# Edge blocks of an adjacency build: eight written out per 32 destinations, then a counted loop of two

## The diff under test

The first eight blocks of every window are written out, each with its own buffer of one-hots and of weighted destinations, and the further blocks follow in a counted loop of two a turn, with two buffers more and semaphores of their own; the loop always has at least one turn. The ten buffers take the place of three and reach into the region of the weights, so the load of the first expert's weights now stands behind the barrier that ends the loop. VectorE shifts the source keys of the eight blocks by the window's offset in one small operation, and each one-hot then compares the node numbers with one number in place of a subtraction and a comparison with two; a block of the counted loop has its key shifted by itself. VectorE's loop over the windows is written out in pairs.

```diff
-OHB = 3
-NBE = NB + OHB - 1
+VISITS = 8
+OHB = 2
+NBE = NB + VISITS + OHB - 1
...
@@ buffers
-        ohs = [XNT[:, 640 * k:640 * k + 640].bitcast(BF16) for k in range(OHB)]
-        ohd = [XNT[:, 1920 + 64 * k:1984 + 64 * k].bitcast(BF16) for k in range(OHB)]
+        ohs = [a.bitcast(BF16) for a in
+               [XNT[:, 640 * k:640 * k + 640] for k in range(3)]
+               + [WREG[:, 640 * k:640 * k + 640] for k in range(4)]
+               + [WREG[:, EQ1 + 640 * k:EQ1 + 640 * k + 640] for k in range(3)]]
+        ohd = [XNT[:, 1920 + 64 * k:1984 + 64 * k].bitcast(BF16) for k in range(VISITS + OHB)]
+        keys = [small[:, 720 + VISITS * k:720 + VISITS * k + VISITS] for k in range(2)]
+        keyr = [small[:, 744 + k:745 + k] for k in range(OHB)]
...
+        summed = [XNT[:, 4544:4544 + 320], WREG[:, 2560:2560 + 320]]
...
+        def early_block(first, j):
+
+            return (first + j).with_bounds(min_val=0, max_val=NBE - 1)
...
@@ SyncE: behind the mixer's loads
             stage_barrier(sp, 0)
+            stage_barrier(sp, 1)
...
             hidden_weights(0, 0)
             output_weights(0, 0)
-            stage_barrier(sp, 1)
...
@@ GpSimd
-                begin, end, lower = window_bounds(pool, w)
+                begin, end, first, lower = window_bounds(pool, w)
+
+                def weighted(o, b):
+                    return pool.tensor_tensor(ohd[o].rearrange("p (q c) -> p q c", q=4),
+                                              eq32[:, ds(b * WIN, WIN)].unsqueeze(1).to_broadcast([P, 4, WIN]),
+                                              wparts[:, ds(b * 4, 4)].unsqueeze(2).to_broadcast([P, 4, WIN]),
+                                              ALU.mult)
+
+                for j in range(VISITS):
+                    pool.wait_ge(s_ohf, w * VISITS + (j + 1))
+                    weighted(j, early_block(first, j)).then_inc(s_odr, 1)
                 with pool.Fori(begin, end, OHB) as place:
                     for k in range(OHB):
...
+                        pool.wait_ge(s_rsf, place + (k + 1))
+                        weighted(VISITS + k, edge_block(place + k, lower)).then_inc(s_rdr, 1)
...
@@ VectorE
-            link(v.scalar_tensor_tensor(wend, wfirst, 1.0, wend, ALU.add, ALU.max))
+            link(v.scalar_tensor_tensor(wend, wfirst, float(VISITS + 1), wend, ALU.add, ALU.max))
...
-            with v.Fori(0, NW) as w:
-                begin, end, lower = window_bounds(v, w)
-                with v.Fori(begin, end, OHB) as place:
-                    for k in range(OHB):
-                        b = edge_block(place + k, lower)
-                        v.wait_ge(s_ohf, place + (k + 1))
-
-                        v.tensor_scalar(ohs[k], iw, srcw[:, ds(b, 1)], windows[:, ds(w, 1)],
-                                        ALU.subtract, ALU.is_equal).then_inc(s_ohr, 1)
+            with v.Fori(0, NW // 2) as pair:
+                for m in range(2):
+                    w = pair * 2 + m
+                    begin, end, first, lower = window_bounds(v, w)
+
+                    def shifted(out, b, n):
+
+                        return v.tensor_scalar(out, srcw[:, ds(b, n)], windows[:, ds(w, 1)], None, ALU.subtract)
+
+                    shifted(keys[m], early_block(first, 0), VISITS).then_inc(s_key, 1)
+                    v.wait_ge(s_key, w + 1)
+                    for j in range(VISITS):
+                        v.wait_ge(s_ohf, w * VISITS + (j + 1))
+                        v.tensor_scalar(ohs[j], iw, keys[m][:, j:j + 1], None, ALU.is_equal).then_inc(s_ohr, 1)
+                    with v.Fori(begin, end, OHB) as place:
+                        for k in range(OHB):
+                            shifted(keyr[k], edge_block(place + k, lower), 1).then_inc(s_keyr, 1)
+                            v.wait_ge(s_keyr, place + (k + 1))
+                            v.wait_ge(s_rsf, place + (k + 1))
+                            v.sem_inc(s_passed[1], 1)
+                            v.tensor_scalar(ohs[VISITS + k], iw, keyr[k], None, ALU.is_equal).then_inc(s_rsr, 1)
...
@@ TensorE
+                    def edge_products(o):
+                        for s in range(T):
+                            last = mm(PS[:, 1536 * k + P * s:1536 * k + P * s + P], ohs[o][:, P * s:P * s + P],
+                                      ohd[o], start=False, stop=False, skip_group_check=True)
+                        return last
+
+                    for o in range(VISITS):
+                        pe.wait_ge(s_ohr, w * VISITS + (o + 2))
+                        pe.wait_ge(s_odr, w * VISITS + (o + 1))
+                        edge_products(o).then_inc(s_ohf, 1)
                     with pe.Fori(begin, end, OHB) as place:
                         for o in range(OHB):
...
+                            pe.wait_ge(s_rsr, place + (o + 1))
+                            pe.wait_ge(s_rdr, place + (o + 1))
+                            edge_products(VISITS + o).then_inc(s_rsf, 1)
```

More of the change, by code:

```diff
@@ L29 @@
 NW = NP // WIN
-EQ0 = 2944
+EQ0 = 2880
 WSTEP = 2048
 assert NP <= WSTEP and WSTEP * NW < 1 << 24
-OHB = 3
-NBE = NB + OHB - 1
-NBV = NBE + OHB - 1
+VISITS = 8
+OHB = 2
+NBE = NB + VISITS + OHB - 1
+NBV = NBE
 TURNS = (NB + OHB - 1) // OHB
-FIRST_BITS, TURN_BITS = 9, 7
+FIRST_BITS, TURN_BITS = 9, 8
 assert NB <= 1 << FIRST_BITS and TURNS < 1 << TURN_BITS and TURNS * NW < 1 << 30 - FIRST_BITS - TURN_BITS
@@ L182, in gps_two_layers @@
         kneg = small[0:HR, 321:322]
-        ohs = [XNT[:, 640 * k:640 * k + 640].bitcast(BF16) for k in range(OHB)]
-        ohd = [XNT[:, 1920 + 64 * k:1984 + 64 * k].bitcast(BF16) for k in range(OHB)]
-        zero_b = XNT[:, 2112:2112 + 64].bitcast(BF16)
-        staged = XNT[:, 2176:2176 + 2 * 960]
-        summed = XNT[:, 4096:4096 + 2 * 320]
-        eq32 = WREG[:, EQ0:EQ0 + NBV * WIN // 2].bitcast(BF16)
+        eq32 = WREG[:, EQ0:EQ0 + NBV * WIN // 2].bitcast(BF16)
+        EQ1 = 10240 - 3 * 640
+        assert EQ0 + NBV * WIN // 2 <= 8192 <= EQ1 and 4 * 640 + 320 <= EQ0
+        ohs = [a.bitcast(BF16) for a in
[5 more added lines that the diff above has]
+        keyr = [small[:, 744 + k:745 + k] for k in range(OHB)]
+        zero_b = XNT[:, 2560:2560 + 64].bitcast(BF16)
+        staged = XNT[:, 2624:2624 + 2 * 960]
+        summed = [XNT[:, 4544:4544 + 320], WREG[:, 2560:2560 + 320]]
         EW = [WREG[:, 0:2048], WREG[:, 2048:4096]]
@@ L309, in gps_two_layers @@
         s_ohf = sem("one_hot_buffer_free")
+        s_key = sem("window_keys_ready")
+        s_keyr = sem("further_key_ready")
+        s_rsr = sem("further_sources_ready")
+        s_rdr = sem("further_destinations_ready")
+        s_rsf = sem("further_buffer_free")
         s_win = sem("window_summed")
@@ L397, in window_bounds @@
             end = held(engine, begin + turns * OHB, 1, NBE * NW)
-            lower = held(engine, begin - first, -NB, NBE * NW) if engine is not nc.tensor else None
-            return begin, end, lower
+            if engine is nc.tensor:
+                return begin, end, None, None
+            first = held(engine, first, 0, NB - 1)
+            return begin, end, first, held(engine, begin - first - VISITS, -NB - VISITS, NBE * NW)
         def held(engine, value, least, most):
@@ L500, in _ @@
             built(pool.iota(bdown, [[-1, NBP]], base=NB, channel_multiplier=0, allow_small_or_imprecise_dtypes=True))
-            built(pool.iota(bthird, [[OHB, NBP]], base=0, channel_multiplier=0, allow_small_or_imprecise_dtypes=True))
-            built(pool.iota(windows[:, :], [[-WSTEP, NW]], base=0, channel_multiplier=0, allow_small_or_imprecise_dtypes=True))
+            built(pool.iota(bthird, [[OHB, NBP]], base=VISITS, channel_multiplier=0, allow_small_or_imprecise_dtypes=True))
+            built(pool.iota(windows[:, :], [[WSTEP, NW]], base=0, channel_multiplier=0, allow_small_or_imprecise_dtypes=True))
             built(pool.iota(iota32[:, :], [[1, WIN]], base=0, channel_multiplier=0, allow_small_or_imprecise_dtypes=True))
@@ L519, in destinations @@
             def destinations(w):
-                begin, end, lower = window_bounds(pool, w)
+                begin, end, first, lower = window_bounds(pool, w)
[7 more added lines that the diff above has]
+                    weighted(j, early_block(first, j)).then_inc(s_odr, 1)
                 with pool.Fori(begin, end, OHB) as place:
                     for k in range(OHB):
-                        b = edge_block(place + k, lower)
[L525 to L529, removed]
+                        pool.wait_ge(s_rsf, place + (k + 1))
+                        weighted(VISITS + k, edge_block(place + k, lower)).then_inc(s_rdr, 1)
             def add_parts(w, k):
                 st = staged[:, 960 * k:960 * k + 960].rearrange("p (s q c) -> p s q c", s=T, q=3)
-                tmp = summed[:, 320 * k:320 * k + 320].rearrange("p (s c) -> p s c", s=T)
+                tmp = summed[k].rearrange("p (s c) -> p s c", s=T)
                 pool.wait_ge(s_stg, w + 1)
```

(5 more changed lines are left out.)

## The program it belongs to

```python
def _L0_gnn_ref(X, W, edge_src, edge_dst, edge_vals):
    Z = jnp.matmul(X, W)
    msg = Z[edge_src] * edge_vals[:, None]
    agg = jax.ops.segment_sum(msg, edge_dst, num_segments=X.shape[0])
    return jax.nn.relu(agg)
...
    xn = _layernorm(x, axis=-1)
    x = x + _L0_gnn_ref(xn, L0_gnn_W, src, dst, edge_weight) + _L0_mix_ref(...)[0]
    x = x + _L0_ffn_ref(_layernorm(x, axis=-1)[None], ...)[0]
    xn = _layernorm(x, axis=-1)
    x = x + _L1_gnn_ref(xn, edge_index, 1250, L1_gnn_alpha, L1_gnn_W, L1_gnn_b) + _L1_mix_ref(xn[None], ...)[0]
    x = x + _L1_ffn_ref(_layernorm(x, axis=-1)[None], ...)[0]
    return x
```

## Baseline

| | us |
|---|---|
| time, median of 3 runs | 2241.21 |
| lowest and highest run | 2235.34, 2242.0 |
| span of the profiled execution | 2257.9 |
| TensorE matmuls busy in it | 1887.0 (84%) |
| VectorE busy | 1250.5 (55%) |
| GpSimd busy | 919.7 (41%) |
| ScalarE busy | 463.9 (21%) |
| the adjacency loop, from 146 to 511 us of the span | 365.00 |

### One profiled run, no edit

One profiled execution on the slowest core, in us unless ns is written; L12 is line 12 of the kernel. 1 busy time (PEld: TensorE's weight loads), 2 busy tenths in 40 slices (PEclk: granted clock), 3 DMA queues, 4 the chain that ended last, 5 costly groups with the idle time before them and its releaser, 6 DMA issues.

```text
span 2257.9 us, 31130 instructions
## 1 busy us (share of the span) xinstructions
PE 1887.0 (84%) x8553; PEld 1021.3 (45%) x8554; DVE 1250.5 (55%) x3216; ACT 463.9 (21%) x1047; POOL 919.7 (41%) x1144
## 2 busy tenths in 40 slices
PE   5887777779879999999998877878787887878676
PEld 3347777764434444444446434334343343433222
DVE  4356767671343212560223676776867777777643
ACT  2101111110110110110313223223232332323222
POOL 1026667770200000000000266667666766667653
PEclk9978989999878999999999989889898998989877
DMA  3000000000000010100001399999999998999997
GB/s 132 0 20 0 0 0 0 0 0 0 19 10 19 19 37 28 71 23 0 0 0 57 150 345 362 344 359 359 349 355 341 389 359 338 367 358 370 306 235 171
DMA packets 108092, 355.28 MB, mean 157 GB/s; under 512 B 13837, under 2 KB 19341, under 8 KB 108027
## 3 DMA queue, kind: packets, MB, share of 16 engines
q0 software_dynamic: 91136, 327.72, 40.5%
q1 hardware_dynamic: 16890, 26.84, 3.4%
HBM read 351.95 MB, written 2.56 MB: 157 GB/s over the span
## 4 chain that ended last, share of the span: by engine, by line
PE 57%; POOL 12%; DMA 11%; issue 10%; DVE 5%; POOLq 3%; ACT 2%; DVEq 1%; ACTq 0%
PE PS L1527 13%; DMA ARENA<-in_L_ffn_w_dram,WREG 11%; POOL ARENA L575 8%; PE PS L1311 7%; PE PS L1386 6%; PE PS L1348 6%; PE PS L1323 4%; PE PS L1420 4%; POOL XNT L526 2%; POOL XNT L535 2%; DVE ARENA L1133 2%; PE PS L1486 2%; PE PS L1239 2%; PE PS L1440 2%; PE PS L1408 2%
## 5 line engine op out<-in xcount | busy, mean ns | idle before, releaser
L575 POOL DMA_INDIRECT ARENA<-in_L_ffn_w_dram,WREG x640 | 641.5, 1002 | 641.8 <-issue 498.0
L1527 PE MATMUL PS<-ARENA 128*128 128x512 f32 x1280 | 661.9, 677 | 215.8 <-ACT ARENA L713 215.7
L1133 DVE CUSTOM_DVE_ANT_0 ARENA<-ARENA 128x512 f32<-128x512 f32 x640 | 422.8, 690 | 249.4 <-DMA ARENA<-in_L_ffn_w_dram,WREG 233.1
L1527 PEld LDWEIGHTS PS<-ARENA 128*128 128x128 f32 x1280 | 271.1, 218 | 575.3 <-ACT ARENA L713 317.7
L713 ACT ACTIVATE ARENA<-ident,WREG 128x128 f32<-128x128 f32 x640 | 230.9, 396 | 661.9 <-DVE WREG L1137 411.7
L907 DVE TENSOR_SCALAR XNT<-iota,edgef,windows 128x1280 bf16<-128x1280 int16 x384 | 252.5, 707 | 108.9 <-PE PS L1311 105.6
L1311 PE MATMUL PS<-XNT 128*128 128x128 bf16 x3840 | 264.5, 232 | 41.9 <-POOL XNT L526 39.6
L526 POOL TENSOR_TENSOR XNT<-WREG,wparts 128x128 bf16 x384 | 181.9, 483 | 239.2 <-issue 186.5
L1311 PEld LDWEIGHTS PS<-XNT 128*128 128x128 bf16 x3840 | 242.2, 105 | 64.3 <-POOL XNT L526 46.9
L971 DVE SCALAR_TENSOR_TENSOR X<-PS,WREG,X 128x512 f32<-128x512 f32 x70 | 52.6, 751 | 173.4 <-PE PS L1386 173.4
L1348 PE MATMUL PS<-XNT,WREG 128*128 128x512 f32 (+1 forms) x384 | 144.9, 536 | 0.0
(11 more groups left out here) (308 smaller groups left out, 1589.5 us busy)
## 6 DMA issues: line engine op xcount, KB each, us to landing
ARENA<-in_L_ffn_w_dram,WREG POOLq DMA_INDIRECT x640, 6.2
WREG<-in_L_ffn_W_dram SPq DMA_DIRECT2D x16, 512.0 KB, 3.6
WREG<-in_L_mix_w_qkv_T_dram SPq DMA_DIRECT2D x1, 3072.0 KB, 10.3
X<-in_x_dram SPq DMA_DIRECT2D x1, 2560.0 KB, 10.5
out_dram<-X SPq DMA_DIRECT2D x9, 256.0 KB
WREG<-in_L_ffn_Wq_dram SPq DMA_DIRECT2D x1, 2048.0 KB, 9.6
WREG<-in_L_gnn_W_dram SPq DMA_DIRECT2D x1, 1024.0 KB
WREG<-in_L_mix_W_in_dram SPq DMA_DIRECT2D x1, 1024.0 KB
```

The source lines that it names most:

```text
L575: pool.indirect_dma_start(slot[g % SLOTS][0:rows, :], None, d["L1_ffn_w"], bass.IndirectOffsetOnAxis(ap=rowid[k][0:rows, g:g + 1], axis=0) ...
L1133: last = v.tensor_tensor_reduce(out=down, in0=xcur[k], in1=down, scale=1.0, scalar=0.0, op0=ALU.mult, op1=ALU.add, accum_out=inner[:, g:g ...
L1527: last = mm(bank(6 + k), diag[g % 4], slot[g % SLOTS][:, D:2 * D], start=g == 0, stop=g == GPT - 1)
```

## Measured

Run time stayed within half a per cent, up by 0.39%.

The changed kernel takes 2257.13 us (median of 20 runs) against 2251.72 us for the kernel before in the same 20 turns: a ratio of 1.0039, 95% interval 1.0023 to 1.0056. The change makes the kernel slower, by 5 to 13 us; the two medians lie 5.4 us apart.

A forecast was written before the change was run, and what follows sets the result against it. TensorE was taken to set the pace of the 365 us adjacency loop, with waits for GpSimd to remove: -35 + 11 = -24 us, less 2 us for key shifts, giving 2219 us, range 2188 to 2244 us.

The forecast's parts named there:

- VectorE was no limit: Adjacency loop of the kernel before: VectorE waits 105.6 us for TensorE, so it does not set the pace.
- new key shifts at the starts of windows: VectorE's key shifts at window starts: 2 us taken off the saving of 24 us.
- The blocks grew from 384 to 400: Adjacency loop: every window has at least ten blocks, so 400 in place of 384, 160 more matmuls.
- TensorE's 39.6 us of waits for GpSimd: TensorE's waits for weighted destinations, laid to having only three buffers; with ten, about 35 of 39.6 us should go.
- 11 us of matmuls added: TensorE in the adjacency loop: 160 more matmuls at 69.8 ns each cost 11 us.
- The idle time ahead of its opening matmuls: TensorE's issue gap at window starts, where it reads the next window's bounds: 37.6 us, expected to stay.
- 69.8 ns: TensorE's time per matmul, 284.86 us busy for 4080 matmuls, used to price the 160 added ones.
- The slower outcome: Whole kernel slower than before: chance 0.14, its strongest way being GpSimd as the pace, 2272 us in all.
- GpSimd as the pace: Adjacency loop: weightings at 0.75 us against 0.47 make 9.9 us a window, 396 us for the stage.
- The cheaper compare: VectorE's compare in the adjacency loop: changes nothing while TensorE sets the pace.
- The first expert's weights, loaded later: Load moved behind the adjacency loop: still ahead of its use by a norm and a routing; no cost entered.

## Review

### Why the prediction was wrong

**The step that failed.** The prediction said that VectorE was no limit, because it waited 105.6 us for TensorE, and it took off 2 us for new key shifts at the starts of windows. The single key shifts in the counted loop, and VectorE's waits for their results, it put at nothing. The main cause of the slower kernel is not work but these waits: in the counted loop each block's key is shifted by itself and VectorE waits for that result, in a semaphore operation of its own, before it compares. Its instruction queue then does not get ahead of the compares, and the reading of the next window's bounds, which had passed beside other work, falls into the open. In the changed kernel's trace VectorE is idle for 57.3 us ahead of the windows' shared key shifts, waiting for no engine, and for 14.3 us behind the single shifts. It never waits for another engine, and TensorE waits 50.2 us for it. VectorE's 294 us of work and its idle time add up to the adjacency loop's 370.1 us, within 1 us.

**The number that shows it.** With the two blocks of the counted loop compared with two numbers again, and nothing else undone, the idle time ahead of the shared shifts falls from 57.3 to 11.9 us, the adjacency loop from 370.1 to 323.3 us and the kernel to 2217.35 us (0.9861 of before, 0.9788 to 0.9935). The next bounds are then loaded while the compares run: in one window the load starts at 320.8 us and the last two compares end at 322.25 us, where in the changed kernel it starts at 304.7 us, behind the start of the last compare at 304.39 us. With the shifts then put back but nothing waiting for them the loop takes 326.5 us. With waits of VectorE for its own compares put in, and no single shift, the idle time is 56.5 us, the loop takes 383.1 us and the kernel 2273.49 us (1.0127 of before, 1.0074 to 1.0181). So waits alone are enough for the whole loss, and the shifts without waits cost some 3 us. That is their cost where VectorE has slack; what the single shifts' 16 us of work add where VectorE sets the pace was not measured by itself.

The Trainium skill, page VectorE: DVE Perf Modes (The DRAIN you can't avoid), reports eight copies with a semaphore after each as no slower than with one after the last: the semaphore costs nothing extra there. Here waits of VectorE for itself made a loop of 323.3 us one of 383.1 us; for this kernel the measurement decides. What differs here is that register work for the next window stood behind the waits in the queue. Both kernels with such waits held them with a semaphore operation of its own; whether a wait carried by the compare itself costs as much was not tried, so that part of the mechanism stays open.

**What held, and what the base adds.** The blocks grew from 384 to 400, as forecast. Ten buffers and written-out blocks were forecast to take 24 us out of the kernel, with about 35 of TensorE's 39.6 us of waits for GpSimd gone and 11 us of matmuls added. Without the waits the rest of the change takes out more: the loop goes from 361.4 to 323.3 us, and the kernel is 15 to 48 us faster than before. So there is a gain and the change hides it, some 38 us gained and 47 us lost, by one profiled execution of each kernel. The forecast of 2219 us stood on 2241.21 us, the median of three runs; in the 20 turns the kernel before took 2251.72 us, so 10.5 us of the distance between the forecast and the measured 2257.13 us are the base.

**But not by the terms forecast.** With two numbers in the counted loop TensorE still waits 29.6 us for GpSimd, so that term gave 10 us and not 35. The idle time ahead of its opening matmuls, which was forecast to stay, fell from 37.6 to 27.0 us. And its busy time fell, from 284.85 us for 4080 matmuls (69.8 ns each) to 269.16 us for 4240 (63.5 ns), where 11 us more were forecast: 69.8 ns was no price of a matmul that could be carried over. That the kernel with two numbers in the counted loop came out at 2217.35 us, next to the 2219 us forecast for the change, is luck.

**"VectorE is no limit" said too much of the kernel before, too.** With its compares cut to half the sources, and the edges of the other half left out, the loop before the change falls from 361.4 to 331.7 us, though its rows put only 0.5 us of TensorE's waits down to VectorE. A weighting by GpSimd then takes 415 ns in place of 483, and 22 us of the fall stand as TensorE's own busy time; by which way the compares weighed is not shown.

**The slower outcome was priced for the wrong engine.** The prediction's way to a slower time was GpSimd as the pace: ten weightings at 0.75 us each, two additions and the bounds, 9.9 us a window and 396 us for the loop. GpSimd is what TensorE waits for once VectorE's waits are out, but at 323 us for the loop: 0.75 us took the slowest weightings for all, and their mean there was 0.55 us. In the changed kernel TensorE waits for VectorE.

**The cheaper compare** was forecast to change nothing, and with VectorE's waits out it does not: with no key shift anywhere the kernel takes 2217.98 us, the same as with the shared shift of eight keys. The first expert's weights, loaded later, cost nothing that the traces show: behind the loop the profiled execution takes 1736.8 us with the change, the low end of the 1736.6 to 1747.8 us that the traces of both kernels and their variants show there.

### What to carry to other kernels

Before adding a small operation whose result its own engine needs at once, look at what stands behind it in that engine's queue. Here the waits for VectorE's own results kept its queue from getting ahead, and VectorE was idle for 57.3 us at the starts of windows, where without them it was idle for 11.9 us. Two forms without that loss were measured here: several keys shifted at once at the start of a window, as the shared shift of eight does, and a compare that keeps its two numbers and needs no shift. An engine's long wait for a neighbour does not show that it is no limit: with VectorE's compares halved the loop of the kernel before fell by 29.7 us, although VectorE waited 105.6 us for TensorE in it.

### What the runs showed of the hardware that was not expected

TensorE's granted clock moves within a window of destinations. In the kernel before, the view of short stretches shows the first four blocks or so of a window of destinations, after some 2.7 us without edge products, and then the rest of it (granted clock third from the end):

```profile
304.70:308.70 4.00, 4.00 (x43) 4.00 (x44) 1.90 (x3) 0.00 (x0) 2.15 (x5) 0.58 0.00 0
308.90:311.90 3.00, 3.00 (x50) 2.64 (x47) 1.83 (x3) 0.00 (x0) 2.94 (x5) 1.00 0.00 0
```

Forty-odd matmuls take 4.00 us with a mean granted clock of 0.58, mostly the lower of the two levels (1.2 GHz), and the next fifty take 3.00 us at the higher (2.4 GHz). A stretch without edge products was followed by dearer matmuls here, so the time per matmul over the whole loop, 69.8 ns, holds both levels and was not a constant that could be carried over. Over the loop the mean granted clock was 0.92 before, 0.94 with the change, 0.94 with two numbers in the counted loop, and 0.98 with half the compare in the changed kernel, where a matmul took 257.76 / 4240 = 60.8 ns.
